# Value projections in other PSUM banks, bias additions, context transposes and load order moved in a decoder-layer kernel

## The diff under test

Four things are moved; nothing is computed that was not computed before, except for six idle matmuls.

- The values of chunks 2 and 3 are projected into banks E and D, where C0 and C1 were used, and the product of chunk 2 comes ahead of the scores of head pairs 4 and 5.
- GpSimd adds the output bias to the rows of x one at a time behind head pairs 4 to 7 of chunk 0, where it added all four ahead of chunk 0.
- The four context transposes stand in steps 1, 2, 4, 5 of chunk 0, where they stood in 0, 1, 4, 5. Bank C0 is opened for `pT` of pair 0 at step 1, one step early, with six idle matmuls.
- SyncE issues the loads of chunk 1's query and key rows, and the first feature loads of chunk 0, ahead of the store of chunk 0's second half of features.

```diff
-CTX_STEPS = (0, 1, 4, 5)
+CTX_STEPS = (1, 2, 4, 5)
-OPENED = {(1, 0): (1, 1), (2, 0): (2, 1), (NT - 1, HP - 1): (NT - 1, HP - 3)}
+OPENED = {(0, 1): (0, 0), (1, 0): (1, 1), (2, 0): (2, 1), (NT - 1, HP - 1): (NT - 1, HP - 3)}
@@ prologue_groups
     def values(t):
-        g.append((("v", t), ("A0", "A1", "C0", "C1")[t]))
+        g.append((("v", t), ("A0", "A1", "E", "D")[t]))
@@
     scores(2, 3)
-    values(1)
+    values(1), values(2)
     scores(4, 5)
-    values(2), values(3)
+    values(3)
     scores(6, 7)
@@ FILLERS
-... ("sg", 0, 0): 5, ("pT", 1, 1): 8, ...
+... ("sg", 0, 0): 5, ("pT", 0, 0): 6, ("pT", 1, 1): 8, ...
@@ SyncE
             sp.dma_start(ctx_t, ctx[0, :, :].rearrange("(t p) d -> p t d", p=P)).then_inc(ctxt_loaded, 16)
-            store_features(0, [1])
             load_dots(1, 0)
             load_features(0, 0)
+            store_features(0, [1])
             load_features(0, 1)
             load_dots(1, 1)
             store_features(1)
@@ GpSimd
-            pool.wait_ge(ln1_ready, NT)
-            for t in range(NT):
-                nc.gpsimd.tensor_tensor(x_in[:, t, :], x_in[:, t, :], bo_bc[:, :], ALU.add).then_inc(xb_ready, 1)
             for c in range(NT):
                 for u in range(HP):
                     wait_evac(pool, "s", c, u)
                     wait_evac(pool, "sg", c, u)
                     e = E2[c % 2][:, 2 * u:2 * u + 2, 0:slots(c), :]
                     nc.gpsimd.tensor_tensor(e, e, GW[:, u % 2, :, 0:slots(c), :], ALU.add).then_inc(p_ready, 1)
+                    if c == 0 and u >= HP - NT:
+                        t = u - (HP - NT)
+                        pool.wait_ge(ln1_ready, t + 1)
+                        nc.gpsimd.tensor_tensor(x_in[:, t, :], x_in[:, t, :], bo_bc[:, :], ALU.add).then_inc(xb_ready, 1)
@@ TensorE
             project("v", 1)
+            project("v", 2)
             scores(0, 4)
             scores(0, 5)
-            project("v", 2)
             project("v", 3)
             scores(0, 6)
             scores(0, 7)
```

More of the change, by code:

```diff
@@ L244 @@
 assert len(BANK_OF) == len(GROUPS)
-FILLERS = {("x1T", 0): 5, ("mkT",): 9, ("kfT", 0): 8, ("s", 1, 0): 6, ("sg", 0, 0): 5, ("pT", 1, 1): 8, ("pT", 2, 1): 8, ("pT", NT - 1, HP - 3): 8,
+FILLERS = {("x1T", 0): 5, ("mkT",): 9, ("kfT", 0): 8, ("s", 1, 0): 6, ("sg", 0, 0): 5, ("pT", 0, 0): 6, ("pT", 1, 1): 8, ("pT", 2, 1): 8, ("pT", NT - 1, HP - 3): 8,
            ("x2T", NT - 2): 16, ("x2T", NT - 1): 16, ("x3T", 0): 28, ("x3T", 1): 5, ("up", 0): 6, ("rowT", 1): 13, ("x3T", 2): 13}
```

## The program it belongs to

```python
x = x + attention(layernorm(x))          # q, k, v projections + bias; local softmax minus/plus feature terms;
                                         # out @ out_w.T + out_b
x = x + mlstm(layernorm(x), ctx, ctx)    # q from x, k and v from the context
x = x + experts(layernorm(x))            # sum over 8 experts, relu(x W1 + b1) W2 + b2, gated
```

## Baseline

| what | value |
| --- | --- |
| time, median of 3 (range) | 379.08 us (378.31 to 379.43) |
| profiled execution: its time | 379.25 us |
| profiled execution: span of cores 0 to 7 | 373.3, 375.6, 374.7, 375.3, 375.6, 373.1, 377.3, 373.1 us |
| granted TensorE clock, mean of cores 0 to 7 | 0.982, 0.972, 0.976, 0.977, 0.973, 0.982, 0.968, 0.991 |
| busy on core 6: PE, DVE, ACT, POOL | 94%, 61%, 55%, 25% |
| chain that ended last on core 6 | PE 75%, DVE 14%, ACT 5%, issue 3%, POOL 3% |

### One profiled run, no edit

The page is one execution under the profiler, slowest core; times in us unless marked ns, Lnnn a source line. Parts: engine busy times, 40 slices in busy tenths (PEclk is TensorE's granted clock), DMA queues, the critical chain, the costliest instruction groups (busy, mean ns, idle before and its releaser), DMA issues.

```text
span 377.3 us, 6454 instructions; the slowest of 8 cores (373.1 to 377.3 us)
## 1 busy us (share of the span) xinstructions
PE 356.3 (94%) x2366; PEld 303.4 (80%) x2366; DVE 229.5 (61%) x498; ACT 206.0 (55%) x455; POOL 94.6 (25%) x134
## 2 busy tenths in 40 slices
PE   6999879989999799989999999999999999999995
PEld 4577567777866678779999989899898898889895
DVE  5587874788967946874467336652646536464423
ACT  4544667667653553136434467675656656466442
POOL 8522733264544457635302000000000000000000
PEclk9999885899999989998999999999999999999999
DMA  6448684585674112212100002441331413300001
GB/s 141 66 120 187 146 188 107 104 189 109 173 198 119 56 56 80 91 40 72 57 3 0 2 2 111 133 146 58 111 111 47 139 39 111 113 1 2 1 2 56
DMA packets 29665, 32.88 MB, mean 87 GB/s; under 512 B 7369, under 2 KB 25745, under 8 KB 29634
## 3 DMA queue, kind: packets, MB, share of 16 engines
q1 hardware_dynamic: 28800, 31.42, 31.2%
q10 hardware_dynamic: 834, 1.05, 1.0%
HBM read 26.24 MB, written 4.85 MB: 82 GB/s over the span
## 4 chain that ended last, share of the span: by engine, by line
PE 75%; DVE 14%; ACT 5%; issue 3%; POOL 3%; POOLq 0%; DVEq 0%; ACTq 0%
PE bankA L1831 10%; PE bankB L1851 7%; PE bankC L1831 7%; PE bankC L1851 6%; PE bankB L1831 6%; PE bankE L1851 5%; PE bankD L1851 5%; PE bankC L1632 3%; PE bankE L1597 2%; PE bankD L1643 2%; PE bankD L1742 2%; PE bankA L1606 2%; PE bankB L1622 2%; PE bankB L1555 1%; PE bankA L1611 1%
## 5 line engine op out<-in xcount | busy, mean ns | idle before, releaser
L1505 DVE TENSOR_TENSOR hidr<-kf,hidr 128x512 fp32r<-128x512 f32 x64 | 44.7, 698 | 88.2 <-ACT kf L1051 88.1
L781 POOL TENSOR_TENSOR E<-E,GP 128x512 f32<-128x512 f32 (+1 forms) x32 | 36.6, 1146 | 47.4 <-DVE GP L1206 47.1
L1831 PE MATMUL bankA<-qkhl,split 128*128 128x512 f32 (+1 forms) x192 | 44.0, 367 | 0.0
L1049 ACT ACTIVATE hidr<-bankA,b1p 128x512 fp32r<-128x512 f32 (+1 forms) x32 | 20.3, 635 | 37.3 <-PE bankA L1831 37.3
L1831 PEld LDWEIGHTS bankA<-qkhl,split 128*128 128x128 f32 x192 | 31.3, 189 | 4.9 <-issue 0.3
L1851 PEld LDWEIGHTS bankB<-split,hidr 128*128 128x128 f32 x240 | 32.2, 190 | 3.4 <-DVE hidr L1505 1.4
L1851 PE MATMUL bankB<-split,hidr 128*128 128x256 f32 x240 | 34.0, 283 | 0.7 <-DVE hidr L1505 0.7
L1851 PE MATMUL bankC<-split,hidr 128*128 128x256 f32 x240 | 33.9, 282 | 0.0
L1017 ACT ACTIVATE GP<-bankC 128x512 f32<-128x512 f32 (+1 forms) x32 | 17.5, 546 | 26.9 <-PE bankC L1632 26.5
L1851 PEld LDWEIGHTS bankC<-split,hidr 128*128 128x128 f32 x240 | 31.0, 191 | 0.1
L1831 PE MATMUL bankC<-qkhl,split 128*128 128x256 f32 (+1 forms) x144 | 29.9, 352 | 0.0
(11 more groups left out here) (324 smaller groups left out, 744.0 us busy)
## 6 DMA issues: line engine op xcount, KB each, us to landing
wraw<-in_w SPq DMA_DIRECT2D x16, 512.0 KB, 3.5
qk_tm<-in_w SPq DMA_DIRECT2D x8, 512.0 KB, 3.3
wqkv_sb<-in_w SPq DMA_DIRECT2D x8, 512.0 KB, 4.1
f_dram<-split SPq DMA_DIRECT2D x14, 192.0 KB, 2.8
split<-f_dram SPq DMA_DIRECT2D x14, 192.0 KB
split<-qk_dram SPq DMA_DIRECT2D x12, 128.0 KB, 3.0
split<-f_dram SPq DMA_DIRECT2D x14, 96.0 KB
qk_dram<-qkhl_late SPq DMA_DIRECT2D x2, 512.0 KB, 7.5
```

Source lines behind the costliest of these rows:

```text
L781: nc.gpsimd.tensor_tensor(e, e, GW[:, u % 2, :, 0:slots(c), :], ALU.add).then_inc(p_ready, 1)
L1049: nc.scalar.activation(hidr[:, n % RING, 0, i * w:(i + 1) * w], bank("up", n)[:, i * w:(i + 1) * w], ACT.Relu, bias=b1p[:, e, k:k + 1])
L1505: nc.vector.tensor_tensor(hidr[:, n % RING, 1, :], hid[:, n % RING, :], hidr[:, n % RING, 0, :].bitcast(F32), ALU.subtract).then_inc(hid_s ...
L1831: ins = nc.tensor.matmul(dst[:, o:o + chunks * P], w1p[e % 2][w][:, c, k * P:(k + 1) * P], x3[s][:, c, tokens], start=m == 0, stop=m == le ...
```

## Timing with the edit

Faster: a run takes 0.57% less time than it did.

| | before | after |
| --- | --- | --- |
| time, median | 378.43 us (20 runs) | 376.01 us (20 runs) |
| ratio, 95% interval | | 0.9943 (0.9921 to 0.9964) |
| profiled execution: its time | 379.25 us | 380.1 us |
| span of cores 0 to 7 | 373.3, 375.6, 374.7, 375.3, 375.6, 373.1, 377.3, 373.1 | 372.4, 373.2, 370.2, 371.2, 372.5, 376.9, 372.0, 378.1 |
| granted clock of cores 0 to 7 | 0.982, 0.972, 0.976, 0.977, 0.973, 0.982, 0.968, 0.991 | 0.991, 0.986, 0.991, 0.995, 0.986, 0.977, 0.991, 0.972 |

The kernel is 0.57% faster, about 2.2 us. The medians are of all 20 runs; the ratio leaves out a few slow ones, in which one or more cores took much longer. So core 6 is shown, an undisturbed one.

A forecast was written before the change was run, and what follows sets the result against it. Near 40 to 56 us a chain through TensorE and VectorE was taken to bind, not TensorE's work. From 379.1 us, 1.4 us for the waits (0.6 and 0.8) and 2 for the clock gave 375.7 us, range 373.2 to 378.6.

The forecast's parts named there:

- The term for the value products: Value products of chunks 2 and 3, run earlier in banks E and D instead of waiting for bank C: 0.6 us gained.
- The clock term: Core 6's 0.50 clock between 56 and 64 us: escaping it worth about 4 us, 2 us counted for the idle matmuls.
- The half: About half of the clock's 4 us was counted, since one core that still falls keeps the slowest core's time.
- The wait at the first step: Chunk 0, step 0: the first context transpose's 1.99 us wait for bank E goes, six idle matmuls replace it; 0.8 us gained.
- its strongest way to end slower: Early value products leave TensorE idle before the last scores, the clock falls there, about 4 us lost: 381.7 us; slower 0.10.
- GpSimd's additions and the load order: GpSimd's additions, 2.80 us, end well before its next work, so moving them gains nothing; load order only moves slack.

## Review

### Why the prediction was right, and which of its terms were not

The prediction was 375.7 us, 3.4 us below the 379.1 us it started from. The time measured was 376.01 us. That it lies within 0.4 us is partly luck: the 379.1 us was the median of three runs, and over 20 runs the kernel before took 378.43 us. The gain by the ratio is 2.2 us, so the forecast gain was too high by a third of itself. The main cause was named: the clock of chunk 0. The term for the value products had the wrong sign.

**Main cause.** At chunk 0's first step TensorE stood idle for about 2 us, waiting for VectorE to empty bank E, and some microseconds later six of eight cores worked at a granted clock of 0.50, 1.2 GHz, between 56 and 60 us. The change moves the first context transposes, which waited there, a step later and puts six idle matmuls in their place, and the mean clock of the eight cores between 56 and 64 us rose from 0.63 to 0.95. From the second scores of chunk 1 to the end of chunk 0's steps it took 18.96 us instead of 20.81. Two kernels show that the idle matmuls do this. The changed one without its six idle matmuls was back at 379.39 us, ratio 1.0019 (0.9975 to 1.0064), with the clock at 0.65 in that place. The old one with nothing but the six, put into the wait itself, had a ratio of 0.9957 (0.9925 to 0.9989), a clock of 0.97, and 18.40 us for that stage. The Trainium skill, on its page "TensorE: Matmul & The Clock Gate", section "Part 1: The HAM clock gate", says that a monitor sets the clock "based on how busy the PE has been recently", between 1.2 and 2.4 GHz. By that rule the traces agree: on six of eight cores a low stretch stands behind the idle one, and after the change, with the idle one filled, no core is at 0.50 between 56 and 60 us. Not every core follows: before the change one had the same wait of 1.99 us and stayed at 1.00, and with only the transposes moved and the idle matmuls one core of eight was at 0.50 all the same (56 to 64 us). What tells such cores apart is not shown.

**The clock term, 2 us.** It was sized as half of the 4 us by which two cores of one execution differed. The stage from chunk 1's second scores to chunk 0's output transposes shrank by 1.85 us as the mean of the cores. At a clock of 1.00 it takes 18.36 us in the old order (one core before, seven cores of the kernel with only the idle matmuls) and 18.82 in the new one (six cores), so the low clock cost the mean core 2.45 us before and 0.14 after: the clock gave 2.3 us, and 0.46 were lost again to other parts of the change (below). So the size was nearly right. The half was taken for the wrong reason, though: it was to allow for one core that still falls and keeps the time, while hardly any core fell (none at 0.50 at 56 to 60 us, two at 0.59 and 0.60). A core that fell in full lost 3.5 us (21.9 against 18.36 us); the mean core lost less, since part of the cores had escaped before the change.

**The wait at the first step, 0.8 us.** It was foreseen that the transposes' move takes the 2 us wait away and that the idle matmuls fill part of it. The two scores of chunk 1 are 2.65 instead of 3.84 us apart, 1.2 us less. But the transposes come later and so the stage behind them is longer at full clock: 18.66 us on most cores of the kernel with only this move and the idle matmuls, against 18.36. That leaves 0.9 us. This term was right.

**The value products, 0.6 us gained.** This step failed. The products of chunks 2 and 3 do run earlier in the free banks, and the feature sum behind them starts 0.44 us earlier (9.14 against 9.58 us after the scores of pair 3, means over the cores). But the scores of the last two pairs now wait 1.73 and 0.85 us for ScalarE to empty their own banks. The work that had filled this time is gone from it, TensorE stands idle, and the clock falls: 0.61 between 44 and 48 us as a mean of the cores, where it was 0.90. The sum takes 1.91 us instead of 1.02 on cores at half clock throughout it, and chunk 1's first scores start 0.75 us later (13.58 against 12.83 us after the scores of pair 3). In the three kernels with the products moved this stretch took 13.43 to 13.75 us, in the five others 12.75 to 13.02. Moved alone, the products made the kernel slower, ratio 1.0052 (1.0012 to 1.0091). The prediction had this as its strongest way to end slower, and priced it at 4 us. The low clock came there on every core (0.50 to 0.69 between 44 and 48 us in the changed kernel), but cost the mean core under 1 us, because it was short: by chunk 1's first scores all cores were back at 1.00 or nearly. Where it lasted through all six idle matmuls that stand ahead of these scores in both kernels (2.12 and 2.24 us for them instead of 1.31), the stretch took 14.5 and 14.6 us; on the other six cores it took 13.2 to 13.3.

**GpSimd's additions and the load order, nothing.** Right within what the times can resolve: both moved alone gave 1.0003 (0.9975 to 1.0032). The reason given for the additions read the trace one step too far: the wait of 2.74 us is that of the second addition to the probabilities. The next work behind the bias additions is the first one, and it waited 2.41 us:

```profile
51.09 0.72 POOL L781 TENSOR_TENSOR E<-E,GP 128x256 f32<-128x256 f32 x1 [2.41 <-DVE GP L1206]
```

The argument holds with this number too. In chunk 0 there is a small cost. On cores at full clock the stage from the second scores to the output transposes took 18.82 us with the loads and additions moved beside the transposes and idle matmuls, and 18.66 us without them; moved alone, they made it 18.52 us instead of 18.36. Both give 0.16 us. Which of the two it comes from was not separated.

**The sum.** Gained: 1.2 us at the wait and 2.3 from the clock. Lost: 0.75 with the value products, 0.3 with the later transposes, 0.16 with the additions or loads. That is 2.3 us, against 2.2 by the ratio. The forecast of 3.4 was too high by the value products' term (0.6 gained against 0.75 lost). That the two figures agree so well is partly luck: one is the mean of the cores over the stages around chunk 0, in one execution, the other the slowest core of many, and such a mean can be 0.9 us off without any change of the time (with only the loads and additions moved the second stage took 19.91 us where it was 20.81). The moves of the transposes and the six idle matmuls without the rest had a ratio of 0.9927 (0.988 to 0.9975), which cannot be told from the whole change's 0.9943 (0.9921 to 0.9964).

**What stays open.** In the profiled execution after, two cores ended at 376.9 and 378.1 us and the other six at 370.2 to 373.2. On the slowest a load of features for chunk 2 landed late, TensorE waited 1.37 us for it, and the clock of 100 to 140 us was 0.83. From chunk 1's output transposes to chunk 2's it took about 24 us on these two cores, and 20.5 to 21.5 on the others. Late loads of this kind appear on single cores of other kernels too: on two cores of the unchanged one, with 1 us lost. In the changed kernel they came on four cores, with waits of 0.31 to 1.96 us. Whether the change makes them more frequent was not tested.

A second low clock lies outside the sum. On five of eight cores before the change and three after, the clock fell once more between 124 and 140 us, and the way from chunk 2's output transposes to chunk 3's took 23.9 to 24.0 us (26.4 on the slowest core after) instead of 22.4. The stretch on core 6, which fell, and on core 0, which did not, both before:

```profile
132.00:136.00 4.00, 3.99 (x32) 0.63 0.00 0
...
132.00:136.00 4.00, 3.39 (x33) 1.00 0.02 4
```

It came on no core with the transposes and idle matmuls alone, nor with the value products put back, and on four to six cores in the other four kernels. With one profiled execution of each, it is not shown whether this is the edits' doing. If it is, a part of the gain, and of what the value products cost, lies there.

### What to carry to other kernels

Before filling or closing a wait, read the granted clock in the 15 us behind it: here a wait of 2 us cost 2.45 us more, as a mean of the cores, through the low clock after it. Idle matmuls into a bank that was already free cost nothing in such a wait (1.28 us of them in 1.99 us), and are worth a trial by themselves before any work is reordered. Moving real work out of a wait, ahead of it, leaves the wait empty; if what follows is bound by another engine, nothing is gained and the clock may fall.

### What the runs showed of the hardware

- An idle stretch of 1.29 us, behind a stage with other short waits, was followed by 0.50 between 56 and 60 us on six of eight cores, but not on core 0, which had the same stretch and stayed at 1.00. How much of this is due to the one stretch and how much to the short waits before it was not separated.
- The fall comes late. The 1.99 us of idle time ended at 52.28 us on core 6 of the kernel before, the clock in 52 to 56 us was still 0.82, and it was 0.50 from 56 us on, with TensorE busy throughout. So the cause is to be looked for ahead of the row that shows the low clock.
- The same kernel differs from core to core: before the change six cores were at 0.50 between 56 and 60 us, one at 0.89 and one at 1.00, in one execution and with the same instructions.
